# Decoder layer: feed-forward weights prepared during batch 1's self-attention heads, the drain and the tail in another order, and half of batch 1's rounding on GpSimd

## The diff under test

- The 2 MB of feed-forward weights are loaded once batch 0's self scores are done, into the memory of batch 0's keys and queries. The sums of absolute values are made in the self heads of batch 1 (heads 9 to 11), the first matrix on VectorE and the second on ScalarE, where ScalarE summed both in the cross heads before. Scaling and rounding on GpSimd, bounding on VectorE and the step to bf16 on ScalarE stand between self head 14 of batch 1 and cross head 3 of batch 0. The bf16 weights lie in the memory of batch 0's values. Bounding and the step to bf16 are done in halves.
- scale_x, quantise_x, the transposes of x and the row of scales of batch 0 come one head later.
- In the drain, the table load for silu moves behind step 3 on ScalarE; the convolutions of batch 0 move behind the last cross stages on TensorE (the first stands at step 4); VectorE's taps start at step 2 instead of step 0, and the last of them moves behind the quantisation of batch 1. Silu takes another order.
- On TensorE the row of scales and the transposes of batch 1 come ahead of the turns of piece 2, and the turns of piece 3 stand behind two first products.
- The first half of batch 1's rounding, on VectorE before, is done by GpSimd; its second half stays on VectorE.

```diff
@@ -112,6 +112,9 @@
         self.x0, self.x1 = sb("x0", [P, B, TT, D]), sb("x1", [P, B, TT, D])
         self.ident, self.ident_b = sb("ident", [P, P]), sb("ident_b", [P, P], bf16)
         self.eps_t, self.power = sb("eps_t", [P, TT]), sb("power", [P, TT])
+        self.spare = sb("spare", [P, 2048])
+        self.w_abs, self.w_mean, self.w_scale = sb("w_abs", [P, 2, 2]), sb("w_mean", [P, 2]), sb("w_scale", [P, 2])
+        self.ones, self.minus_round, self.plus_round = sb("ones", [P, P]), sb("minus_round", [P, 1]), sb("plus_round", [P, 1])
         self.ident_loaded, self.consts_made = sem("ident_loaded"), sem("consts_made")
         self.x0_loaded = [sem(f"x0_loaded{b}") for b in range(B)]
 
...
@@ -184,7 +189,7 @@
     xn = sb("xn", [P, TT, D])
     xt = [sb(f"xt{b}", [P, KT, T]) for b in range(B)]
     kq = [sb(f"kq{b}", [P, H // 2, 2, T]) for b in range(B)]
-    v_tok = [sb(f"v_tok{b}", [P, TT, H * HD]) for b in range(B)]
+    v_tok = [core.spare[:, :].rearrange("p (t c) -> p t c", t=TT), sb("v_tok1", [P, TT, H * HD])[:, :, :]]
     prob = sb("prob", [P, 4, TRI])
     prob_t = sb("prob_t", [P, 4, TRI])
     nmax = sb("nmax", [P, 4, 2])
...
-def feed_forward(nc, memory, core, t, before, cross, out):
...
+def forward_weights(nc, core, t, before):
+
+    F = 1024
+    ROUND = 1.5 * 2.0 ** 23
+    PIECES, HALVES = 4, 2
+
+    def sem(name):
+        return core.sem("g_" + name)
+
+    sources = [t["f_w1"].rearrange("(k p) n -> p k n", p=P), t["f_w2"].rearrange("(k p) n -> p k n", p=P)]
+    w_q = [core.spare[:, 1024 * n:1024 * n + 1024].bitcast(bf16).rearrange("p (k n) -> p k n", n=src.shape[2])
+           for n, src in enumerate(sources)]
+
+
+    w_in = [before.kq[0][:, 4 * n:4 * n + 4, :, :].rearrange("p a n t -> p (a n t)") for n in range(2)]
+
+    w_abs, w_mean, w_scale, ones = core.w_abs, core.w_mean, core.w_scale, core.ones
+    minus_round, plus_round = core.minus_round, core.plus_round
+    sum_bank = core.y[:, T:T + 2]
+
+    consts_made = core.consts_made
+    weights_loaded = [sem(f"w{n + 1}_loaded") for n in range(2)]
+    w_abs_done = [sem(f"w{n + 1}_abs_done") for n in range(2)]
+    w_sum_ready = sem("w_sum_ready")
+    w_step = sem("w_step")
+    w_rounded, w_bounded, w_quantised = ([sem(f"w{n + 1}_{done}") for n in range(2)]
+                                         for done in ("rounded", "bounded", "quantised"))
+
+    def half_of(w, half):
+
+        return w[:, F * half:F * half + F]
+
+    def matrix(flat, n):
+
+        return flat.rearrange("p (k n) -> p k n", n=sources[n].shape[2])
+
+    def sync(sp):
+        def load():
+
+            sp.wait_ge(before.s_ready.sem, before.s_ready.after(0, 16))
+            for n in range(2):
+                sp.dma_start(matrix(w_in[n], n), sources[n]).then_inc(weights_loaded[n], 16)
+
+        return load
+
+    def gpsimd(pool):
+        def constants():
+
+            nc.gpsimd.memset(ones[:, :], 1.0).then_inc(consts_made, 1)
+            nc.gpsimd.memset(minus_round[:, :], -ROUND).then_inc(consts_made, 1)
+            nc.gpsimd.memset(plus_round[:, :], ROUND).then_inc(consts_made, 1)
+
+        def round_weights(n, piece):
+
+            if n == 0 and piece == 0:
+
+                pool.wait_ge(w_step, 2)
+            if piece == 0:
+                pool.wait_ge(weights_loaded[n], 16)
+            w = w_in[n][:, 512 * piece:512 * piece + 512]
+            nc.gpsimd.tensor_scalar(w, w, w_scale[:, n:n + 1], ROUND, ALU.mult, ALU.add).then_inc(w_rounded[n], 1)
+
+        return constants, round_weights
+
+    def scalar(act):
+        def sum_weights(half):
+
+            act.wait_ge(before.pv_done.sem, before.pv_done.after(0, 16))
+            act.wait_ge(weights_loaded[1], 16)
+            nc.scalar.activation(half_of(core.spare, half), half_of(w_in[1], half), ACT.Abs,
+                                 accum_out=w_abs[:, half, 1:2]).then_inc(w_abs_done[1], 1)
+
+        def finish_weights(n, half):
+
+            if n == 0 and half == 0:
+                act.wait_ge(consts_made, 4)
+            act.wait_ge(w_bounded[n], half + 1)
+            flat = core.spare[:, 1024 * n:1024 * n + 1024].bitcast(bf16)
+            nc.scalar.activation(half_of(flat, half), half_of(w_in[n], half), ACT.Identity,
+                                 bias=minus_round[:, 0:1]).then_inc(w_quantised[n], 1)
+
+        return sum_weights, finish_weights
+
+    def vector(dve):
+        def sum_weights(half):
+
+            dve.wait_ge(weights_loaded[0], 16)
+            nc.vector.tensor_reduce(w_abs[:, half, 0:1], half_of(w_in[0], half), axis=AX.X, op=ALU.add,
+                                    apply_absolute_value=True).then_inc(w_abs_done[0], 1)
+
+        def mean_of_weights():
+
+            dve.wait_ge(w_sum_ready, 1)
+            nc.vector.tensor_scalar(w_mean[:, :], sum_bank, 1.0 / (D * F), 1e-5, ALU.mult,
+                                    ALU.max).then_inc(w_step, 1)
+            dve.wait_ge(w_step, 1)
+            nc.vector.reciprocal(w_scale[:, :], w_mean[:, :]).then_inc(w_step, 1)
+
+        def bound_weights(n, half):
+
+            w = half_of(w_in[n], half)
+            dve.wait_ge(w_rounded[n], PIECES // HALVES * (half + 1))
+            nc.vector.tensor_scalar(w, w, ROUND + 1.0, ROUND - 1.0, ALU.min, ALU.max).then_inc(w_bounded[n], 1)
+
+        return sum_weights, mean_of_weights, bound_weights
+
+    def tensor(pe):
+        def sum_weights(values):
+
+            pe.wait_ge(consts_made, 3)
+            for done in w_abs_done:
+                pe.wait_ge(done, HALVES)
+            pe.wait_ge(before.y_lo_done.sem, before.y_lo_done.after(1, values))
+            for half in range(HALVES):
+                last = nc.tensor.matmul(sum_bank, ones[:, :], w_abs[:, half, :], start=(half == 0),
+                                        stop=(half == HALVES - 1))
+            last.then_inc(w_sum_ready, 1)
+
+        def sums_read():
+
+            pe.wait_ge(w_step, 1)
+
+        return sum_weights, sums_read
+
+    return Phase(sync, gpsimd, scalar, vector, tensor, 0), ForwardWeights(
+        w_q, w_mean, w_quantised, minus_round, plus_round)
+
+
+def feed_forward(nc, memory, core, t, before, cross, weights, out):
 
 
 
...
+        def round_act(b, half):
+
+            at = slice(NF // 2 * half, NF // 2 * half + NF // 2)
+            pool.wait_ge(scaled_done.sem, scaled_done.after(b, half + 1))
+            nc.gpsimd.tensor_scalar(flat(hq[:, b, at, :]), flat(act_out[:, b, at, :]), ROUND, ROUND, ALU.add,
+                                    ALU.subtract).then_inc(hq_done[b][half], 1)
+
+        return constants, diagonal, reciprocal_deviation, first_tap, round_act
 
...
         X_HI_STEPS, X_LO_STEPS = [3, 4, 8, 11], [4, 5, 10, 12]
+
+        W_ABS_STEPS, W_SUM_STEP = [9, 11], 13
         block = ctx.enter_context(nc.Block())
 
         @block.sync
         def _(sp):
             load_constants, load_weights, moves = attention.sync(sp)
             load_cross_weights, load_cross = cross.sync(sp)
+            load_weights_in = forward_w.sync(sp)
             load_forward, store, finish = forward.sync(sp)
             load_constants()
             for g in range(1, GROUPS):
@@ -1910,6 +1983,7 @@
             for g in range(GROUPS):
                 moves(1, g)
             load_cross_weights()
+            load_weights_in()
             load_cross()
             load_forward()
             store(0)
@@ -1922,12 +1996,17 @@
             nc.gpsimd.memset(core.power[:, :], -0.5).then_inc(core.consts_made, 1)
             a_start, a_step = attention.gpsimd(pool)
             x_start, x_step = cross.gpsimd(pool)
-            constants, diagonal, round_weights, reciprocal_deviation, first_tap = forward.gpsimd(pool)
+            weight_constants, round_weights = forward_w.gpsimd(pool)
+            constants, diagonal, reciprocal_deviation, first_tap, round_act = forward.gpsimd(pool)
             a_start()
+            weight_constants()
 
             for b in range(B):
                 for h in HEADS:
                     a_step(b, h, b == 0, True, b < LAST)
+                    if b == LAST and h >= 14:
+                        for piece in (2 * h - 28, 2 * h - 27):
+                            round_weights(0, piece)
                     if b == LAST:
                         if h == 12:
                             x_start()
@@ -1942,32 +2021,36 @@
                         constants()
                     if b == LAST and h == 7:
                         reciprocal_deviation(0)
-                    if b == LAST and h >= 13:
+                    if b == LAST and 13 <= h < 15:
                         first_tap(0, h - 13)
                     n = 16 * b + h - 9
                     if 0 <= n < 12:
                         diagonal(n)
-                    n = 16 * b + h - 16
-                    if 0 <= n < 8:
-                        round_weights(n // 4, n % 4)
+                    if b == 0 and h < 2:
+                        for piece in (2 * h, 2 * h + 1):
```

(130 more changed lines are left out.)

47 lines of the change are left out of this document (6 added, 41 removed).

## What the kernel has to compute

```python
x = x + self_attention(layernorm(x))            # 16 heads of 64, rope, causal, output projection
x = x + cross_attention(layernorm(x), context)  # 16 heads of 16, output projection
x = x + ffn(layernorm(x))

def act_quant(x):                               # one scale for each token
    scale = 127 / clip(max(abs(x), axis=-1), 1e-5)
    return clip(round(x * scale), -128, 127) / scale

def weight_quant(w):                            # one scale for the whole matrix
    scale = 1 / clip(mean(abs(w)), 1e-5)
    return clip(round(w * scale), -1, 1) / scale

def ffn(x):                                     # w1 1024 x 256, w2 256 x 1024
    h = act_quant(x) @ weight_quant(w1).T
    h = silu(depthwise_conv1d(h, conv_w, conv_b))   # 3 taps along the tokens, 1024 channels
    return act_quant(h) @ weight_quant(w2).T
```

## Baseline

| | |
|---|---|
| median of three runs | 227.0 us |
| the three runs | 226.37, 227.0, 249.71 us |
| profiled execution, its own time | 226.43 us |
| span of the slowest core in it (core 3) | 224.4 us |
| spans of the eight cores | 222.8 to 224.4 us |
| TensorE matmuls busy | 195.5 us (87%) |
| VectorE busy | 159.0 us (71%) |
| ScalarE busy | 131.8 us (59%) |
| GpSimd busy | 118.7 us (53%) |

### Profiler output for the unedited kernel

The page is one execution under the profiler, slowest core; times in us unless marked ns, Lnnn a source line. Parts: engine busy times, 40 slices in busy tenths (PEclk is TensorE's granted clock), DMA queues, the critical chain, the costliest instruction groups (busy, mean ns, idle before and its releaser), DMA issues. The chain is left out here.

```text
span 224.4 us, 4387 instructions; the slowest of 8 cores (222.8 to 224.4 us)
## 1 busy us (share of the span) xinstructions
PE 195.5 (87%) x1426; PEld 148.9 (66%) x1426; DVE 159.0 (71%) x407; ACT 131.8 (59%) x399; POOL 118.7 (53%) x210
## 2 busy tenths in 40 slices
PE   1798999999999999999999898898647899489784
PEld 1576377756777787877788685696335567368672
DVE  1169757997798448779376886577978667839975
ACT  2100335765568766878677889959829485253650
POOL 0337536783669329547627886579937570102100
PEclk9999999999999999999999999999995899959999
DMA  5874951483032393000000480000000000000002
GB/s 124 193 245 140 210 142 38 99 255 84 0 94 67 62 315 103 0 4 0 0 3 0 110 272 1 4 0 0 3 0 0 1 3 0 0 3 0 1 0 93
DMA packets 13062, 14.99 MB, mean 67 GB/s; under 512 B 2672, under 2 KB 9584, under 8 KB 13040
## 3 DMA queue, kind: packets, MB, share of 16 engines
q1 hardware_dynamic: 12848, 14.46, 24.1%
q10 hardware_dynamic: 192, 0.26, 0.3%
HBM read 10.00 MB, written 0.52 MB: 47 GB/s over the span
## 5 line engine op out<-in xcount | busy, mean ns | idle before, releaser
L946 POOL TENSOR_SCALAR x_prob<-x_prob,x_rden 128x256 f32<-128x256 f32 x64 | 30.8, 494 | 19.2 <-DVE x_rden L1134 19.2
L373 POOL TENSOR_TENSOR s_rotated<-s_straight,s_crossed 128x512 f32<-128x512 f32 x16 | 20.4, 1275 | 19.0 <-DVE s_crossed L517 18.9
L381 POOL TENSOR_SCALAR s_prob<-s_prob,s_rden 128x128 f32<-128x128 f32 x32 | 18.4, 576 | 17.7 <-DVE s_rden L552 17.6
L1042 ACT ACTIVATE x_prob<-score,x_nmax 128x256 f32<-128x256 f32 x44 | 20.7, 492 | 8.4 <-DVE x_nmax L1129 8.4
L1270 PE MATMUL turned<-ident,x_prob 128*128 128x128 f32 x128 | 20.9, 289 | 0.7 <-POOL x_prob L946 0.7
L441 ACT ACTIVATE s_prob<-score,s_nmax 128x128 f32<-128x128 f32 x21 | 7.8, 372 | 23.1 <-DVE s_nmax L546 23.1
L1270 PEld LDWEIGHTS turned<-ident,x_prob 128*128 128x128 f32 x128 | 14.3, 144 | 6.3 <-issue 2.7
L546 DVE TENSOR_REDUCE s_nmax<-score 128x1 f32<-128x128 f32 (+1 forms) x42 | 12.9, 348 | 6.9 <-PE score L671 6.8
L633 PE MATMUL out_bank<-s_xt,s_wqk 128*128 128x256 f32 x64 | 16.8, 407 | 0.3 <-DVE s_crossed L517 0.2
L1129 DVE TENSOR_REDUCE x_nmax<-score 128x2 f32<-128x512 f32 x22 | 14.9, 679 | 1.7 <-PE pair L1254 1.7
L633 PE MATMUL pair<-s_xt,s_wqk 128*128 128x256 f32 x64 | 15.3, 381 | 0.6 <-DVE s_crossed L517 0.6
(11 more groups left out here) (220 smaller groups left out, 625.7 us busy)
## 6 DMA issues: line engine op xcount, KB each, us to landing
s_kq<-s_rotated SPq DMA_DIRECT2D x60, 64.0 KB, 2.1
s_wqk<-a_w_qk SPq DMA_DIRECT2D x8, 256.0 KB, 7.7
f_w_in<-f_w SPq DMA_DIRECT2D x2, 1024.0 KB, 8.8
s_wv<-a_w_v SPq DMA_DIRECT2D x2, 512.0 KB, 8.0
x<-x SPq DMA_DIRECT2D x2, 256.0 KB, 6.2
x<-a_w_o SPq DMA_DIRECT2D x1, 512.0 KB, 5.4
s_stage<-a_w_o SPq DMA_DIRECT2D x1, 512.0 KB, 7.1
x_prob<-c_w_k SPq DMA_DIRECT2D x1, 512.0 KB, 4.8
```

Of the source, the lines that this page charges most:

```text
L373: nc.gpsimd.tensor_tensor(rotated[:, g % 2, :, n % 2, :], straight[:, n % 2, :, :], crossed[:, n % 2, :, :], ALU.add).then_inc(rotated_don ...
L381: nc.gpsimd.tensor_scalar(pr[:, 0:P], pr[:, 0:P], rden[:, h % 4, 0:1], 1.0, ALU.mult, ALU.mult)
L946: last = nc.gpsimd.tensor_scalar(pr, pr, rden[:, h % 4, q:q + 1], 1.0, ALU.mult, ALU.mult)
L1042: last = nc.scalar.activation(prob[:, t % 4, at], s_bank(b, t)[:, at], ACT.Exp, bias=nmax[:, t % 4, q:q + 1], accum_out=den[:, t % 4, q:q ...
```

## On the chip

Run time went up by 0.6%.

The changed kernel takes 228.09 us, median of 8 runs, against 226.61 us for the kernel before, timed beside it in 8 runs: 1.006 of it, with an interval of 1.003 to 1.009. It is slightly slower; 221.6 us had been forecast.

The account below looks back on a forecast made before the run. TensorE was taken to bound the self heads, softmax waits to hold batch 1's cross heads, VectorE to bound the tail from 201 us. 227.0 - 3 - 2 - 1.8 + 0.4 + 1 = 221.6 us, 217.5 to 226 us in 8 of 10 cases.

Parts of the forecast that it names:

- The gain in the cross heads of batch 1: Cross heads of batch 1: of more than 4 us that TensorE idles there, 3 us come off.
- the cost in the self heads: In and just behind batch 1's self heads: added weight work mostly hides; 1 us charged for softmax steps that arrive late.
- the reason given for the gain: Batch 1's cross heads: TensorE, busy 10.58 of 15 us, waits for softmax steps queued behind feed-forward work, which leaves.
- the split: Cross heads of batch 1: statistics and quantisation no longer form one block ahead of the softmax; part of the 3 us.
- The drain: Drain: with table load and convolutions behind, the cross output of batch 1 is ready 2 us sooner.
- The tail: Behind the drain: convolutions fill TensorE's 3.81 us gap and transposes need only the quantised x, bringing another 1.8 us.
- The slower case named: Self and cross heads: softmax delayed, TensorE waits about 6 us, only the tail's 3.4 us return: 230 us; over 2% slower 0.06.
- the smallest term of the sum: Tail: GpSimd's half rounding takes 1.4 us against 0.69 us on VectorE; TensorE's fourth-last product group waits, 0.4 us charged.

Follow-up runs that it names:

- Run 512: Changed kernel, rounding back on VectorE, plus extra GpSimd instructions behind the last output; 512 wide, multiply and add took 0.69 us, add and subtract 1.92 us.

## Review

### Why the forecast of 221.6 us was wrong

**The main cause: one GpSimd instruction, mis-sized by more than three times.** The first half of batch 1's rounding (128 x 1024, add a large constant and subtract it) was priced at 1.4 us on GpSimd, twice the 0.69 us of the 512-wide weight pieces in the trace of before, with 0.4 us of it reaching the end. It took 4.54 us, where VectorE takes 0.69 us. TensorE's last products stand behind it: it was idle for 3.70 us. They then ran at a granted clock of 0.75, which is a mean over 1.2 and 2.4 GHz, after a stretch of 4.5 us with only 0.80 us busy, and from the first of them to the last took 4.46 us instead of 2.86. Counted from the reduction for the last scale, the first product that needed VectorE's or GpSimd's half started 7.68 us later instead of 3.83. Together that is 3.85 us of later start and 1.6 us of slower products, 5.45 us between the slowest cores of the two kernels; by the medians of eight cores the end of the kernel grew by 5.3 us, from 7.5 to 12.8 us. With the rounding back on VectorE and all else as changed the kernel took 223.3 to 224.2 us, 0.988 of before (0.983 to 0.994), and the stretch was 7.5 us again. With only this instruction moved in the kernel before it took 231.2 and 232.1 us, 1.023 of before. That is the cause from both sides.

The step that failed is the choice of the instruction it was priced from. The weight pieces multiply by a column and add a constant; the rounding adds and subtracts. Run 512 wide with VectorE idle, the first form takes 0.69 us and the second 1.92 us, whether the result is bf16 or float32 and whether the numbers come from a column or from the instruction. 1024 wide the second takes 3.65 us with VectorE idle and 4.24 to 4.35 us beside VectorE's rounding. The Trainium skill's page "GPSIMD Engine Reference" (section "Engine selection") calls elementwise work with one input roughly line-rate on GpSimd. Of the two forms, the multiply and add at 0.69 us for 512 elements in each partition is the nearer to that; the add and subtract at 1.92 us is not near it, so here the measurement decides. "Key points" of the same page of the Trainium skill says that the two engines share SBUF interfaces, with contention when VectorE's instruction runs in a 2-port performance mode or has two SBUF inputs. VectorE's rounding has one input, and no run shows the mode it ran in; that the engines slowed each other is measured: 3.65 us became 4.24 to 4.35 us on GpSimd, and 0.69 us became 1.40 us or more in four of VectorE's roundings.

**The gain in the cross heads of batch 1, forecast as 3 us, and the cost in the self heads, forecast as 1 us: 4.2 us came back, and the cost had been over four times too small.** It was said that TensorE, full in the self heads, would hide most of the added sums, rounding and bounding. The heads (64 in all, counted from 0) show otherwise: on time up to head 25, 0.6 us late at head 28, 2.3 us late at head 29, where VectorE waits 1.55 us for TensorE's sum of the weights, and 4.0 us late at head 32, with VectorE waiting 3.9 us in all for GpSimd's pieces; the most is 4.7 us at head 34. From head 42, 4.2 us late, to the last head the whole lag comes back. The two cancel: with only the new order of drain and tail, and the weights prepared as before, the kernel took 192.9 us from the first softmax maximum to the last output, and with the early weights too (rounding on VectorE) 192.6 us. Preparing the weights earlier moved work from one place where it cost time to another where it cost as much.

A part of the reason given for the gain was wrong: that TensorE's idle time between 165 and 180 us, in the cross heads of batch 1, came from the weight steps. Of these only VectorE's 1.25 us bounding at 170.10 us stood in those 15 us; GpSimd's eight pieces stood between 147.4 and 164.0 us and ScalarE's first step to bf16 at 160.4 us. With all of them gone TensorE was busy 10.93 of those 15 us, against 10.99 us on the same core before, at the same clock of 0.77. The gain arose earlier: 2.2 us of the lag come back from head 42 to 46, where the kernel before has ScalarE's four sums of the weights, which the prediction didn't name, and 1.0 us more up to head 55. That the sums are the reason is read from their place and was not tested by itself. With the order alone, which splits statistics and quantisation, the last head was 0.2 us sooner, so the split was worth next to nothing.

Only the sum of the lag is shown, not what carries each part of it. With the rounding on VectorE, bounding two to three steps later took VectorE's waits for GpSimd away and brought head 32 from 4.1 to 1.4 us behind, but left head 42 at 7.3 us and the last at 3.0 us behind, and the kernel at 226.2 us. So VectorE's waits are not a loss that can be taken out by moving the step back; the work costs more yet in the first cross heads.

**The drain: right.** The table load and the convolutions behind the cross output were to bring it 2 us sooner; it came 2.0 us sooner (191.2 to 189.2 us). What each of the two brought was not separated.

**The tail: right, and too small.** Filling TensorE's gap of 3.81 us with the convolutions was priced at 1.8 us. The gap shrank to 0.29 us and the first scaled h of batch 1 came 2.7 us sooner beyond the drain's 2.0. VectorE carried 4.6 of the 4.7 us on to the last scale, as was said. With the order alone 4.4 us stood at the end.

**The slower case named** was one where the added work delays the softmax by 6 us and the gain doesn't come: 230 us. Its lag did arise, 4.7 us at its largest, but was won back; what made the kernel slower was not that case but the smallest term of the sum. By the medians of eight cores the heads gave 0 us where 2 us net had been forecast, the drain 2.0 us for 2, the tail 2.7 us for 1.8, and the end cost 5.3 us for 0.4.

### What to carry to other kernels

Price an instruction that moves to GpSimd from a row with the same operations, not only the same width and types: add-and-subtract was 2.8 times multiply-and-add. If the trace has no such row and the last matmuls wait for the result, take the wide range seriously, and count the clock behind the gap as well. Work taken out of one full stretch and put into another is worth nothing until the receiving stretch is shown to have room on every engine in the chain, which the 60 to 72% that VectorE, ScalarE and GpSimd were busy there before the change don't show; one instruction per head, compared between the two traces head by head, shows where time is lost and where it comes back.

### What the runs showed of the hardware that was not expected

- GpSimd's two-operation instruction on 128 x 512 float32 took 0.62 to 0.69 us as multiply and add and 1.92 to 2.08 us as add and subtract or add and add; a single add took 1.50 us. Output type and kind of operand made no difference of more than 0.16 us.
- VectorE's and GpSimd's instructions slowed each other: VectorE's rounding of 128 x 1024 took 0.69 us with GpSimd idle, 1.41 us within GpSimd's 4.54 us, and in a row of them beside GpSimd either 0.69 us or 1.40 to 1.41 us; GpSimd's took 3.65 us with VectorE idle and 4.24 to 4.54 us beside it. Bounding 128 x 1024 of the weights on VectorE took 0.86 to 1.18 us in the changed kernel, where GpSimd was busy beside all four, and 0.67 to 0.72 us where it stood later and GpSimd was idle for part of that time.
- Up to the first instruction that differs, the softmax heads of two kernels start within 0.05 us of each other, measured from the first head, so that a shift of half a microsecond can be placed at its step.
